# A recurrent network in half lanes, with the candidate rows one block late

### What does this kernel compute?

```
x  = emb_table[input_ids]                    # B=2048 rows, T=50 tokens, H=128, V=12500
xp = x @ kernel + b_i                        # 3H gates: z, r, candidate
for t in range(T):
    rec = h @ rec_kernel + b_r
    z = sigmoid(xz + rz);  r = sigmoid(xr + rr)
    hh = tanh(xh + r * rh)
    h = z * h + (1 - z) * hh
last = h at each row's last token            # from input_mask
logits = last @ emb_table.T                  # [2048, 12500]
```

### What was edited?

All blocks become half lanes. Stage one goes through the halves of lanes 0 and 1, stage two through the halves of lane 2 with those of lane 3 between them (150 blocks), stage three through the halves of lane 3 (50 blocks). In stages one and two ("skewed") the candidate rows of a block are added behind the r and c products of the next block, and the tanh, the keep and the new state move with them. The candidate gets three PSUM banks, r and z keep two each, and units get one; in stage three, where two candidate banks are used, the third one serves units too. Units are counted singly: stage two has one in front of the candidate rows in every block and a second one behind the update gate in every third block; stage three has one in front and one behind. In stages one and two ScalarE copies a front unit right behind the reset gate; in stage three it copies units behind the tanh. The numbers of gathers and units in all, and of units beside the recurrence, stay.

```diff
+CSETS = 3
-    order = [lanes[0], lanes[1]] * T + [lanes[2], a, lanes[2], b] * (T // 2) + [a, b] * (T - T // 2)
-    return order, 2 * T, lambda g: g >= 2 * T, [range(0, 4), range(4, 6), range(6, 8)]
+    a, b = [(lane, 0, HALF) for lane in range(LANES)], [(lane, HALF, HALF) for lane in range(LANES)]
+    order = [a[0], a[1], b[0], b[1]] * T
+    second = len(order)
+    order += [a[2], b[2], a[3], a[2], b[2], b[3]] * (T // 2)
+    third = len(order)
+    order += [a[3], b[3]] * (T - T // 2)
+
+    def units(g):
+        if g < second:
+            return 0, 0, False
+        return 1, int(g >= third or (g - second) % 3 == 2), False
...
+        b.c_set = g % CSETS if b.skewed else (g - skewed) % (CSETS - 1)
+        b.c_free, c_user[b.c_set] = c_user[b.c_set], g
...
-        c_ps = psum("c_ps", [P, SETS, BANK])
-        x_ps = psum("x_ps", [P, 2, CHUNK])
+        c_ps = psum("c_ps", [P, CSETS, BANK])
+        x_ps = psum("x_ps", [P, CHUNK])
+        x_banks = (x_ps[:], c_ps[:, CSETS - 1])
...
+            def unit_beside(b, w):
+
+                u, j = w // UPP, w % UPP
+                pair, bank = pairs[u], bank_of(b, w)
+                if w == 0:
+                    pe.wait_ge(s_lo, len(CHUNKS))
+                elif b.skewed:
+                    pe.wait_ge(s_copied[(w - 1) % UPP], (w - 1) // UPP + 1)
...
             for g, b in enumerate(blocks):
-                step(g, b)
+                products(g, b)
+                if b.skewed:
+                    beside(b)
+                if g > 0 and blocks[g - 1].skewed:
+                    candidate_rows(g - 1, blocks[g - 1])
+                update_gate(g, b)
+                if not b.skewed:
+                    beside(b)
+                    candidate_rows(g, b)
+                for w in b.behind:
+                    unit_beside(b, w)
...
             for g, b in enumerate(blocks):
-                gate(g, b)
+                reset_gate(g, b)
+                if b.skewed:
+                    for w in b.front:
+                        copy_unit(w // UPP, w % UPP, bank_of(b, w))
+                if g > 0 and blocks[g - 1].skewed:
+                    candidate(g - 1, blocks[g - 1])
+                update_gate(g, b)
...
+                if not b.skewed:
+                    candidate(g, b)
+                for w in (*(() if b.early or b.skewed else b.front), *b.behind):
+                    copy_unit(w // UPP, w % UPP, bank_of(b, w))
...
             for g, b in enumerate(blocks):
-                update(g, b)
+                before = blocks[g - 1] if g > 0 else None
+                if before and before.skewed:
+                    keep(g - 1, before)
+                scaled(g, b)
+                if before and before.skewed:
+                    new_state(g - 1, before)
+                if before and before.parts:
+                    state_parts(g - 1, before)
+                if b.vocab >= 0:
+                    low_part(b.vocab)
+                if not b.skewed:
+                    keep(g, b)
+                    new_state(g, b)
```

More of the change, by code:

```diff
@@ L39 @@
     vocab: int = -1
-    pair: int = -1
+    front: range = range(0)
+    behind: range = range(0)
+    early: bool = False
+    skewed: bool = False
+    c_set: int = 0
+    c_free: int = -1
 @dataclass
@@ L52, in schedule @@
 def schedule(T):
-    lanes = [(lane, 0, LANE) for lane in range(LANES)]
-    a, b = (3, 0, HALF), (3, HALF, HALF)
-    order = [lanes[0], lanes[1]] * T + [lanes[2], a, lanes[2], b] * (T // 2) + [a, b] * (T - T // 2)
-    return order, 2 * T, lambda g: g >= 2 * T, [range(0, 4), range(4, 6), range(6, 8)]
+    a, b = [(lane, 0, HALF) for lane in range(LANES)], [(lane, HALF, HALF) for lane in range(LANES)]
[8 more added lines that the diff above has]
+        return 1, int(g >= third or (g - second) % 3 == 2), False
+    return order, second, third, units, [range(0, 4), range(4, 6), range(6, 8)]
 def plan(T, chunks):
-    order, split_from, carries, groups = schedule(T)
+    order, split_from, skewed, units, groups = schedule(T)
     RING = 8
@@ L100, in plan @@
         blocks[4 * i].vocab = i
-    pairs, carriers = [], [g for g in range(len(blocks)) if carries(g)]
+    unit = 0
+    for g, b in enumerate(blocks):
+        b.skewed = g < skewed
+        front, behind, b.early = units(g)
+        b.front, b.behind = range(unit, unit + front), range(unit + front, unit + front + behind)
+        unit += front + behind
+    assert unit % 2 == 0
+    c_user = [-1] * CSETS
+    for g, b in enumerate(blocks):
+        b.c_set = g % CSETS if b.skewed else (g - skewed) % (CSETS - 1)
+        b.c_free, c_user[b.c_set] = c_user[b.c_set], g
+    pairs = []
     for group in groups:
@@ L106, in plan @@
             for h in group:
[L107 to L111, removed]
+                parts = blocks[latest[h]].parts if i == 0 else 0
+                for b in blocks:
+                    if 2 * len(pairs) in (*b.front, *b.behind):
+                        assert blocks.index(b) > max(latest[h], 4 * len(chunks) - 4)
+                pairs.append(Pair(2 * h, v0, width, parts))
     assert len(pairs) == 2 * LANES * len(chunks)
-    return blocks, pairs, len(carriers)
+    return blocks, pairs, unit // 2
 def gru_logits(nc, ids, mask, emb, w_in, w_rec, bias, out):
@@ L138, in gru_logits @@
     blocks, pairs, BESIDE = plan(T, CHUNKS)
+    SKEWED = sum(b.skewed for b in blocks)
     table = nc.dram_tensor("gate_table", [FREEZE + 1, G], F32).ap()
@@ L244, in gru_logits @@
         s_out = [sem(f"s_out{p}") for p in range(PUTS)]
+        table_banks = (z_ps[:, 0], z_ps[:, 1], r_ps[:, 0], r_ps[:, 1])
         def tiles_at(i):
@@ L253, in width_at, with bank_of @@
             return CHUNKS[i][1]
+        tail_banks = (x_banks, (z_ps[:, 0], z_ps[:, 1]))
+        def bank_of(b, w):
+            return x_ps[:] if b.skewed else x_banks[w % UPP]
         def rows_at(rows, i):
@@ L379, in turn_rows @@
                 for j, m in tiles:
-                    turned = nc.tensor.transpose(x_ps[:, bank, j * P:j * P + m], emb_rows[0:m, slot, j, :],
+                    turned = nc.tensor.transpose(x_banks[bank][:, j * P:j * P + m], emb_rows[0:m, slot, j, :],
                                                  ident[0:m, 0:m].bitcast(F32))
@@ L394, in project @@
                         pe.wait_ge((s_proj_dve, s_proj_act)[j % 2], tiles_made(i - 1)[1] + j // 2 + 1)
-                    bank = (z_ps, r_ps)[j // 2][0:m, j % 2, 0:G]
+                    bank = table_banks[j][0:m, 0:G]
                     high = rowsT_hi[:, i % 2, j * P:j * P + m]
@@ L455, in unit @@
                                  start=False, stop=True).then_inc(s_unit, 1)
-            def unit_beside(u, j):
-                pair = pairs[u]
-                if u == 0:
+            def unit_beside(b, w):
+                u, j = w // UPP, w % UPP
+                pair, bank = pairs[u], bank_of(b, w)
+                if w == 0:
                     pe.wait_ge(s_lo, len(CHUNKS))
-                else:
+                elif b.skewed:
+                    pe.wait_ge(s_copied[(w - 1) % UPP], (w - 1) // UPP + 1)
+                else:
+                    if j == 0:
+                        pe.wait_ge(s_copied[1], u)
+                    else:
+                        pe.wait_ge(s_state, SKEWED)
                     pe.wait_ge(s_copied[j], u)
@@ L465, in unit_beside, with parts_of, products @@
                     pe.wait_ge(s_state_lo, pair.parts)
[L466 to L472, removed]
+                unit(pair, j, bank)
+            def parts_of(b):
+                return (s[:, b.lane, b.c0:b.c0 + b.width] for s in (state, state_hi, state_lo))
+            def products(g, b):
+                h, high, low = parts_of(b)
+                r_bank, c_bank = r_ps[:, g % SETS, 0:b.width], c_ps[:, b.c_set, 0:b.width]
                 for slot, use in zip(b.slots, b.uses):
                     pe.wait_ge(s_gather[slot], 16 * 2 * use)
-                pe.wait_ge(s_z, g + 1)
+                if g >= SETS:
+                    pe.wait_ge(s_r, g - SETS + 1)
                 add_rows(r_bank, b, 1, True)
@@ L478, in step @@
                     pe.wait_ge(s_start, 2 if b.lane < 2 else 4)
-                if g >= SETS:
-                    pe.wait_ge(s_state, max(b.prev, g - SETS) + 1)
+                if max(b.prev, b.c_free) >= 0:
+                    pe.wait_ge(s_state, max(b.prev, b.c_free) + 1)
                 if not b.split:
@@ L483, in step @@
                     add_state(c_bank, h, 2, True).then_inc(s_rec, 1)
-                    add_rows(z_bank, b, 0, True)
-                    add_state(z_bank, h, 0, False).then_inc(s_z_in, 1)
                 else:
@@ L492, in step, with update_gate, beside, candidate_rows @@
                     add_low(c_bank, low, 2).then_inc(s_rec, 1)
-                    add_rows(z_bank, b, 0, True)
+            def update_gate(g, b):
+                h, high, low = parts_of(b)
+                z_bank = z_ps[:, g % SETS, 0:b.width]
```

(82 more changed lines are left out.)

### Where does the old version spend its time?

One profiled execution on the slowest core, in us unless ns is written; L12 is line 12 of the kernel. 1 busy time (PEld: TensorE's weight loads), 2 busy tenths in 40 slices (PEclk: granted clock), 3 DMA queues, 4 the chain that ended last, 5 costly groups with the idle time before them and its releaser, 6 DMA issues.

```text
span 1205.5 us, 17546 instructions
## 1 busy us (share of the span) xinstructions
PE 1069.6 (89%) x6031; PEld 807.6 (67%) x6031; DVE 796.2 (66%) x1481; ACT 694.0 (58%) x1203; POOL 765.7 (64%) x812
## 2 busy tenths in 40 slices
PE   7968777778787778778899999999999999999997
PEld 6964444444444444444588888888888888888775
DVE  5645555555555555555677788888888877777554
ACT  4544344444444444444477777777777788888543
POOL 0017777777777777777777777777777777664000
PEclk9989999999999999999999999999999999999999
DMA  8986565656565656565588898998889999998698
GB/s 260 350 319 175 166 175 166 175 166 176 166 175 167 175 167 174 167 175 167 169 247 292 292 294 296 294 296 296 294 294 296 294 298 327 314 306 268 241 363 334
DMA packets 127495, 294.29 MB, mean 244 GB/s; under 512 B 18096, under 2 KB 33456, under 8 KB 127408
## 3 DMA queue, kind: packets, MB, share of 16 engines
q0 software_dynamic: 51200, 157.34, 44.6%
q1 hardware_dynamic: 76208, 135.84, 31.8%
HBM read 171.30 MB, written 121.81 MB: 243 GB/s over the span
## 4 chain that ended last, share of the span: by engine, by line
PE 49%; POOL 33%; issue 11%; DMA 4%; DVE 1%; ACT 0%; SPq 0%; DVEq 0%; ACTq 0%
POOL gathered L369 33%; PE x_ps L452 6%; PE x_ps L453 6%; PE x_ps L454 6%; PE z_ps L432 3%; PE r_ps L432 3%; PE r_ps L419 3%; DMA out_dram<-logits 3%; PE c_ps L419 2%; PE z_ps L419 2%; PE c_ps L436 2%; PE r_ps L433 2%; PE r_ps L436 2%; PE z_ps L433 2%; PE c_ps L433 2%
## 5 line engine op out<-in xcount | busy, mean ns | idle before, releaser
L369 POOL DMA_INDIRECT gathered<-gate_table,index x800 | 763.8, 955 | 337.6 <-issue 234.4
L570 ACT ACTIVATE table_rows<-r_ps,zr_bias 128x512 f32<-128x512 f32 (+1 forms) x250 | 151.2, 605 | 198.5 <-PE r_ps L427 160.4
L572 ACT ACTIVATE z_ps<-z_ps,zr_bias 128x512 f32<-128x512 f32 (+1 forms) x250 | 144.2, 577 | 185.9 <-PE z_ps L427 146.2
L704 DVE SCALAR_TENSOR_TENSOR c_ps<-c_ps,bias_sb,table_rows 128x512 f32<-128x512 f32 (+1 forms) x250 | 162.7, 651 | 132.6 <-PE c_ps L427 100.2
L562 ACT ACTIVATE logits<-x_ps,nan_row 128x512 f32<-128x512 f32 (+1 forms) x325 | 214.4, 678 | 41.5 <-PE x_ps L454 30.4
L709 DVE TENSOR_TENSOR table_rows<-z_ps,state 128x512 f32<-128x512 f32 (+1 forms) x250 | 145.1, 580 | 113.1 <-ACT z_ps L572 112.8
L419 PE MATMUL r_ps<-ident,gathered 128*128 128x128 f32 x800 | 107.7, 248 | 116.3 <-issue 103.8
L713 DVE SCALAR_TENSOR_TENSOR c_ps<-z_ps,table_rows 128x512 f32<-128x512 f32 (+1 forms) x250 | 147.7, 591 | 63.4 <-ACT table_rows L579 62.5
L419 PEld LDWEIGHTS r_ps<-ident,gathered 128*128 128x128 f32 x800 | 84.9, 141 | 134.6 <-issue 126.6
L716 DVE TENSOR_TENSOR state<-table_rows,c_ps 128x512 f32<-128x512 f32 (+1 forms) x250 | 145.4, 582 | 26.0
L579 ACT ACTIVATE table_rows<-c_ps,bias_sb 128x512 f32<-128x512 f32 (+1 forms) x250 | 149.7, 599 | 16.1 <-PE c_ps L419 16.1
(11 more groups left out here) (97 smaller groups left out, 1538.7 us busy)
## 6 DMA issues: line engine op xcount, KB each, us to landing
out_dram<-logits SPq DMA_DIRECT2D x192, 512.0 KB, 4.2
gate_table<-table_rows SPq DMA_DIRECT2D x24, 768.0 KB, 5.4
gathered<-gate_table,index POOLq DMA_INDIRECT x800
emb_rows<-in_L_rec_emb_table_dram SPq DMA_DIRECT2D x48, 256.0 KB, 5.8
out_dram<-logits SPq DMA_DIRECT2D x8, 213.0 KB, 3.9
logits<-in_r_input_ids_dram SPq DMA_DIRECT2D x1, 400.0 KB, 4.9
logits<-in_r_input_mask_dram SPq DMA_DIRECT2D x1, 400.0 KB, 6.5
gate_table<-table_rows SPq DMA_DIRECT2D x2, 192.0 KB, 9.4
```

The costliest lines, as they stand in the source:

```text
L369: nc.gpsimd.indirect_dma_start(tile_rows(slot, n).bitcast(F32), None, table, bass.IndirectOffsetOnAxis(ap=index[:, tile, b.t:b.t + 1], axi ...
L570: nc.scalar.activation(r, r_bank, ACT.Sigmoid, bias=zr_bias[:, 1:2]).then_inc(s_r, 1)
L704: nc.vector.scalar_tensor_tensor(out=c_bank, in0=c_bank, scalar=bias_sb[:, 1, 2:3], in1=r, op0=ALU.add, op1=ALU.mult).then_inc(s_scaled, 1)
```

### How fast was the old version?

| | measured |
|---|---|
| the profiled execution's own time; its span | 1207.31 us; 1205.5 us |
| busy over the span: TensorE, VectorE, ScalarE, GpSimd | 89%, 66%, 58%, 64% |
| one gather (L369), 800 of them: mean | 955 ns |
| TensorE busy from 300 to 400 us (stage one) | 79.79 us |
| TensorE busy from 700 to 800 us (stage two) | 100.00 us |
| GpSimd busy in the same two windows | 75.61 and 75.91 us, 81 and 80 gathers |
| VectorE on a 128x256 half in stage two, mean of each operation: scale, new, low part, state, keep, high part | 493, 433, 426, 422, 418, 317 ns |
| granted TensorE clock, mean | 0.984 |

### What happened to the run time?

Slower: a run takes 2.1% more time than it did.

The changed kernel takes 1232.27 us (median of 8 runs, 1230.99 to 1233.96) against 1207.41 us before (8 runs): a ratio of 1.0208, with a 95% interval of 1.0197 to 1.0219. It is 24.9 us slower.

A forecast was written before the change was run, and what follows sets the result against it. The prediction took the gathers to set the pace in the first two stages. It added 12 us from stage two and nothing certain from stage three to 1206.6, giving 1218 us, range 1202 to 1240.

The forecast's parts named there:

- the wait for the single PSUM bank of the logits units in stage two: Stage two: a unit waits until the one before is copied; 0.35 us per three blocks, 17 us over 50 groups.
- the stage-two term: Stage two: 12 us added to 1206.6, from 17 us of stall of which some fills existing slack.
- the discount: Stage two: some of the 17 us of stall fills existing slack, so only 12 us count.
- the gathers set the pace of stage two: First two stages: GpSimd starts row gathers 0.3 us apart and waits for nothing else; 1.255 us each.
- as tight as before: Stage two, TensorE: three half blocks and four units make 7.63 us, against 7.53 for their six gathers.
- the danger: Stage two: VectorE's six operations fill the whole 2.51 us period, so its wait for the tanh becomes dangerous.
- Stage three was counted as nothing: Stage three: 0 to 0.14 us a block, 0 to 7 us over 50 blocks; nothing certain in the sum.
- the one feared: Stage three: unit copies move behind the tanh, directly ahead of the next reset gate; 0 to 0.14 us a block.
- Stage one was right: Stage one: TensorE has room, busy 80 of 100 us, so nothing was expected from the change.

### Why was the prediction right in its direction and wrong in its size?

**The main cause of the 24.9 us is the wait for the single PSUM bank of the logits units in stage two.** With the second unit of every third block put into the r bank, and nothing else moved, the kernel fell from 1232.27 us to 1212.25. A group of three half blocks and four units fell from 8.13 us to 7.70, and the 50 groups of the stage make 21.5 us. The forecast had named this wait and put it at 0.35 us a group; it measured 0.43. The mechanism was right.

The Trainium skill says in "Perfetto Trace Analysis", section "Matmuls", that independent matmul groups should rotate through different PSUM banks, so that the evacuation of one overlaps the next group's matmuls. The trace agrees: 0.43 us a group between one bank and two.

**The step that failed is the size of the stage-two term, the discount in it above all.** The sum had 12 us for stage two, and the stage got 22.7 us longer. About 5 us of the gap are the discount: the forecast turned 17 us of stall into 12, since "some of the stall fills existing slack". There was no slack to fill. From 700 to 900 us the trace of before shows no wait of TensorE at all, and TensorE's engine time made 7.59 us a group there, with 100 busy us of 100. Another 4.5 us are the wait itself, 21.5 us instead of 17, and 5.5 us are the half lanes, which the sum had at nothing; a better start of the stage takes 4.4 us off.

**That the gathers set the pace of stage two, as the forecast had it, is not borne out.** Six gathers at its 1.255 us need 7.53 us, less than the 7.59 of a group before, and TensorE shows no wait for a gathered row there from 700 to 900 us. Gathers and matmuls kept the same 7.59 us, GpSimd with one gather in six of 1.02 us instead of 0.95; what lengthened that one is not shown. After the change GpSimd waits for TensorE 34 times from 600 to 960 us, 24.9 us in all, after 0.6 us before.

**The half lanes are not free on TensorE.** The forecast called three half blocks and four units, 7.63 us, "as tight as before". Without the bank wait they take 7.70 us against 7.59 before, 5.5 us over 50 groups. A reading of the timeline, not tested alone, accounts for some of it: where transposed rows end and other matmuls begin, the first 128x256 product is followed by the next after 0.19 us instead of 0.12, and there are six such places in a group now, where there were five.

**VectorE was not the danger.** The forecast added six mean durations to 2.51 us a block and called VectorE full. With one more operation of some 0.42 us in every third block, 21 us of work, the changed kernel took 1232.54 us instead of 1232.27: nothing that can be told. The durations of neighbours overlap (an operation of 0.42 us from 798.00 us, the next from 798.34); VectorE was busy 82.9 us of 100, and the wait for the tanh is where it idled. It had 38.3 us of that from 600 to 960 us, and 25.4 us with the extra work.

**Stage three was counted as nothing and cost 2.7 us, by another way than the one feared.** The forecast feared that copies directly ahead of the next reset gate would delay it. They do not: the gate starts 0.32 us after the last low product of r after the change as before it. What the block does have is the candidate rows between its two units, and so one more step from rows to other matmuls; it took 3.09 us instead of 3.01. With both engines put back to the orders of before in this stage it took 3.01 us again. That run also took away a wait of 0.23 us a block for VectorE, so the step as the cause is a reading of the timeline and not shown alone. The end of the kernel did not follow: it took 1233.01 us, and its tail 82.1 us instead of 77.6.

**Stage one was right.** The forecast expected nothing there, and its last new state starts at 592.47 us, 592.61 before.

**The sum.** In stage two the bank wait makes 21.5 us and the half lanes 5.5; the first groups of that stage run 4.4 us closer to the steady pace than before (384.8 is 50 times 7.59 plus 5.3; 407.4 is 50 times 8.13 plus 0.9). Stage three adds 2.7 us, the tail takes off 0.9. That is 24.4 us, the difference of the spans.

What stays open is what makes the rest of the 0.11 us between whole and half lanes, and in part why the tail gets longer when stage three ends earlier. Some of that is in the traces. With the orders of before, TensorE's weight load stands 1.8 us for the last new state at the start of the tail, as in the kernel before; the changed kernel has no such wait. The tail's copies then wait longer for stores of logits, ScalarE 31.7 us instead of 26.0 and VectorE 26.5 instead of 21.2. And three other kernels whose tail is the changed one's took 79.0 to 79.4 us for it, so the 77.6 is itself a low one. Why the stores hold the copies longer is not shown.

### What carries over to other kernels?

Where an engine shows no gap and a second one has nearly the same period, a new wait can count in full, as here: look for slack in the period (7.59 us of TensorE against 7.53 us of gathers), not in busy shares. A bank that another engine empties is worth a look wherever its next writer is ready before the copy has ended (0.22 us before, here). A bank that happened to be free at that moment, the r bank once its gate is read, gave 20 us back; putting back the orders of stage three gave nothing that can be told. When work is moved on one engine, the order on the engine that answers it may have to move too: moving the units of stage three alone, without their copies, cost 20 us.

### What was not expected of the hardware?

A matmul that waited here paid twice. The unit behind the bank wait started 0.22 us later than with the r bank (0.34 us after the last z matmul instead of 0.12), and its second matmul followed 0.34 us after the first instead of 0.24. Its first weight load starts only with it, at 800.97 us, where without the wait that load starts 0.11 us ahead of it, at 804.84 for 804.95. Of the 0.43 us a group, this second part is about 0.1 at that unit. The next front unit, which waits for the copy of that one, shows it again (0.33 us to its second matmul):

```profile
802.55 0.28 PE L472 MATMUL c_ps<-state_lo,w_rec_hi 128*128 128x256 f32 x1
...
802.72 0.50 PE L488 MATMUL x_ps<-embT_hi,state_hi 128*128 128x512 f32 x1
...
803.05 0.40 PE L489 MATMUL x_ps<-embT_lo,state_hi 128*128 128x512 f32 x1
```

The busy share of matmuls hides such stalls: 99.20 of 100 us with the wait and 100.00 without it, while the matmuls made were 702 and 743. The Trainium skill, "Trainium Kernel Development and Optimization", section "Performance Expectations", calls matmul busy time a bad metric for how close a kernel is to roofline, and the busy share of weight loads a good one. The trace agrees for these two kernels, which make the same matmuls: weight loads were busy 86.45 us with the wait and 90.05 without it. Against the kernel before the share misleads: its whole lanes need fewer weight loads, which were busy 85.18 us of the same 100, less than in the slower changed kernel.
